# A recommendation tower on one core: sums for pairs of batch tiles past stationary weights, pair features re-laid in three blocks, late buffers in the weight-load slots

## The chip, the cores and the metric

One NeuronCore of one Trainium2 chip runs the whole program. Its engines have queues of their own and meet through semaphores: PE (TensorE, matmuls), ACT (ScalarE), DVE (VectorE), POOL (GpSimd, here the gathers) and SP (SyncE, here nearly all other DMAs). The metric is the time of one execution on the device in microseconds.

## The reference

For 512 samples, 27 embedding rows of 128 values are looked up, one in each of 27 tables. The input of the first layer is these 27 x 128 values, the 351 products of two different rows of a sample, and 16 dense features. Three layers follow, with relu after the first two:

```python
e = jnp.stack([tbl_0[ids[:, 0]], ..., tbl_26[ids[:, 26]]], axis=1)   # (512, 27, 128)
interactions = jnp.einsum('bfd,bgd->bfg', e, e)
z = jnp.concatenate([e.reshape(B, -1), interactions[:, _TRIU_I, _TRIU_J]], axis=1)
h = jnp.concatenate([z, dense_ctx], axis=1)          # (512, 3823)
h = jnp.maximum(h @ W_top1 + b_top1, 0.0)            # (512, 512)
h = jnp.maximum(h @ W_top2 + b_top2, 0.0)            # (512, 256)
y = h @ W_top3                                       # (512, 1)
```

All of it is float32. A float32 operand of a large sum is split in two parts, a rounded "hi" and a rest "lo", and a product is made of three matmuls: hi times hi, hi times lo, lo times hi.

## The kernel before

The 512 samples are four tiles of 128. The 27 features are nine groups of three. `SEQ` lists 36 steps, a tile and a group each; all engines run through it in this order. The tables of 24 features are gathered: POOL issues one indirect DMA for each feature and tile (L277), 96 in all, into six slots of `rows`. The last three features (group `GX`) come from small tables by one-hot matmuls on PE (L481): DVE builds the one-hot columns (L383) and PE looks up for all 512 samples; this is done in the first steps.

A step of a gathered group: PE turns its three [sample, value] tiles into [value, sample] (L469, three banks in turn). ACT copies them sample by sample into `emb_sm` (L293) and makes `emb_hi` (L298), DVE makes `emb_lo` (L368). Then `sum_feature` (L491) adds the group to the first layer: for each feature three matmuls with the embeddings stationary and 512 columns of `w_hi` or `w_lo` moving. PE is given its sums one step after the turns, and at the end holds back eleven features (`HELD`).

The weights come over SP (L237) into five slots `w_raw`, in the order of `SPLITS`; ACT makes `w_hi` (L306) and DVE `w_lo` (L373), in turns between the steps. A slot is free for the next load when its `w_lo` is done.

When all groups of a tile are through, `interact` (L522) makes the products of its rows, 512 small matmul instructions a tile in two halves; the halves of a tile stand one and two steps after its last group. DVE copies them from PSUM to `dots` (L392). To turn them, SP writes `dots` to a scratch tensor in DRAM in four blocks (L208) and reads each block back as rows of pairs (L215, `z`), with the dense features beside them (L247). For the last tile ACT's queue issues half of these. DVE splits `z` (L403, L405), and `sum_pairs_and_dense` adds four rows of 128 pairs to the first layer (L491 again). Then ACT applies relu (L320), PE turns h1 (L544), ACT and DVE split it (L327, L415), and the second layer is twelve matmuls a tile with 256 columns (L555). DVE adds the bias, takes the maximum, multiplies by the third layer's weights and sums (L425, L427). At the very end one small matmul turns the four columns of y (L619), ACT copies them (L356), and SP stores them (L259).

## Time and profile before

| | us |
|---|---|
| median of three runs | 159.31 (158.86 to 159.49) |
| the profiled execution | 157.72 |
| its span, first to last instruction | 155.8 |
| PE busy in the span | 139.2 |
| POOL busy | 95.4 |
| DVE busy | 78.0 |
| ACT busy | 61.8 |

The span is what the trace shows; the 1.9 us around it are the same execution's start and end. Matmuls are pipelined and their records overlap, so the price of one is read from the distance of starts or from the pieces of the chain of waits, not from its record. A piece of that chain is work that nothing else hid. In the rows below a line like "x18" merges eighteen instructions of one kind.

### The profile page before, as it was taken

Reading aid. Unit: us, or ns where it says so; the run is one execution under the profiler, and the core shown is the slowest. Engines: PE = TensorE matmul, PEld = TensorE weight load, DVE = VectorE, ACT = ScalarE, POOL = GpSimd, SP = SyncE. Lnnn points to the kernel's source line nnn. Section 1 sums busy time; section 2 is a strip of 40 time slices with the busy share of each in tenths; the row PEclk is TensorE's granted clock in tenths of the full one; section 3 lists DMA queues with packets and bytes.
Section 4 is the critical chain, followed back from the end, with each engine's and each line's share of the span. In section 5 each row is a group of like instructions: output and inputs, shape, how many; then the busy total and the mean of one; then the engine's idle time right before and its main releaser. Section 6 shows DMA issues by size and latency. Waiting matters only on the chain.

```text
span 155.8 us, 3824 instructions
## 1 busy us (share of the span) xinstructions
PE 139.2 (89%) x1609; PEld 108.6 (70%) x1609; DVE 78.0 (50%) x148; ACT 61.8 (40%) x132; POOL 95.4 (61%) x103
## 2 busy tenths in 40 slices
PE   2699569998999999899999999999999995999672
PEld 1476347766888876688877888898778884878351
DVE  4999499889567856445114434133133324320312
ACT  3453356664597844542320332344104407200030
POOL 3777777777778877777777777777777740000000
PEclk9999968999999999999999999999999999999999
DMA  4855787768578885362112652121125610004300
GB/s 106 289 117 174 246 273 194 250 197 260 176 218 266 265 266 173 98 163 71 53 55 55 181 99 53 56 60 53 55 55 149 132 53 0 4 4 126 52 4 1
DMA packets 19911, 19.86 MB, mean 127 GB/s; under 512 B 10735, under 2 KB 13619, under 8 KB 19894
## 3 DMA queue, kind: packets, MB, share of 16 engines
q1 hardware_dynamic: 15566, 13.01, 28.1%
q0 software_dynamic: 3072, 6.30, 14.8%
q10 hardware_dynamic: 1256, 0.31, 0.9%
q8 instruction: 13, 0.21, 0.5%
q14 instruction: 4, 0.03, 0.1%
HBM read 17.83 MB, written 1.77 MB: 126 GB/s over the span
## 4 chain that ended last, share of the span: by engine, by line
PE 77%; DVE 9%; DMA 7%; ACT 4%; issue 2%; ACTq 0%; DVEq 0%
PE h_ps L491 48%; PE dot_ps L522 8%; PE dot_ps L481 7%; PE tr_ps L469 6%; PE h_ps L555 4%; DVE w_lo L373 3%; DMA w_raw<-tbl_dram 3%; DMA z<-scratch_dram 2%; DVE w_hi L383 2%; DMA scratch_dram<-dots 2%; DVE emb_lo L368 1%; ACT emb_sm L293 1%; DMA looked_up<-ids_t_dram 1%; PE h_ps L487 1%; ACT emb_hi L298 1%
## 5 line engine op out<-in xcount | busy, mean ns | idle before, releaser
L277 POOL DMA_INDIRECT rows<-tbl_dram,idx x96 | 94.6, 985 | 30.7 <-issue 28.4
L491 PE MATMUL h_ps<-w_hi,emb_hi 128*128 128x512 f32 x108 | 44.9, 416 | 0.3 <-DVE w_lo L373 0.3
L491 PE MATMUL h_ps<-w_hi,emb_lo 128*128 128x512 f32 x108 | 42.6, 395 | 0.0
L491 PE MATMUL h_ps<-w_lo,emb_hi 128*128 128x512 f32 x108 | 42.3, 392 | 0.0
L368 DVE TENSOR_TENSOR emb_lo<-tr_ps,emb_hi 128x384 fp32r<-128x384 f32 x32 | 17.8, 556 | 44.9 <-ACT emb_hi L298 44.8
L293 ACT ACTIVATE emb_sm<-tr_ps 128x384 f32<-128x384 f32 x32 | 17.9, 559 | 48.6 <-PE tr_ps L469 48.6
L373 DVE TENSOR_TENSOR w_lo<-w_raw,w_hi 128x512 fp32r<-128x512 f32 x39 | 25.4, 690 | 2.2 <-ACT w_hi L306 2.2
L306 ACT ACTIVATE w_hi<-w_raw 128x512 fp32r<-128x512 f32 x39 | 22.8, 632 | 8.1 <-DMA w_raw<-tbl_dram 5.3
L491 PEld LDWEIGHTS h_ps<-w_hi,emb_lo 128*128 128x128 f32 x108 | 20.3, 188 | 5.0 <-issue 0.4
L491 PEld LDWEIGHTS h_ps<-w_hi,emb_hi 128*128 128x128 f32 x108 | 20.3, 188 | 4.1 <-DVE emb_lo L368 0.7
L491 PEld LDWEIGHTS h_ps<-w_lo,emb_hi 128*128 128x128 f32 x108 | 20.4, 189 | 3.4
L469 PE MATMUL tr_ps<-ident,rows 128*128 128x128 f32 x96 | 16.3, 280 | 0.0
L298 ACT ACTIVATE emb_hi<-tr_ps 128x384 fp32r<-128x384 f32 x32 | 15.4, 482 | 0.0
L522 PEld LDWEIGHTS dot_ps<-emb_sm 128*32 128x32 f32 x1024 | 11.2, 109 | 5.5 <-issue 4.5
L469 PEld LDWEIGHTS tr_ps<-ident,rows 128*128 128x128 f32 x96 | 12.2, 143 | 3.6 <-issue 0.5
L522 PE MATMUL dot_ps<-emb_sm 128*32 128x27 f32 x1024 | 13.5, 195 | 1.2 <-issue 0.7
L320 ACT ACTIVATE w_raw<-h_ps 128x256 f32<-128x256 f32 x8 | 2.6, 381 | 26.4 <-PE h_ps L491 26.4
L481 PE MATMUL dot_ps<-w_hi 128*128 128x512 f32 x12 | 6.6, 617 | 4.8 <-DVE w_hi L383 4.8
L392 DVE COPY dots<-dot_ps 128x432 f32<-128x432 f32 x8 | 4.8, 602 | 8.9 <-PE dot_ps L522 8.9
L383 DVE TENSOR_SCALAR w_hi<-h_ps,table_row 128x512 fp32r<-128x512 f32 x12 | 8.3, 744 | 1.0 <-PE h_ps L487 1.0
L481 PEld LDWEIGHTS dot_ps<-w_hi 128*128 128x128 f32 x12 | 3.1, 266 | 7.8 <-DVE w_hi L383 7.3
L383 DVE TENSOR_SCALAR w_lo<-h_ps,table_row 128x512 fp32r<-128x512 f32 x12 | 8.3, 739 | 0.0
(53 smaller groups left out, 105.4 us busy)
## 6 DMA issues: line engine op xcount, KB each, us to landing
w_raw<-w_emb_dram SPq DMA_DIRECT2D x27, 256.0 KB, 3.0
w_raw<-tbl_dram SPq DMA_DIRECT2D x6, 256.0 KB, 3.5
rows<-tbl_dram,idx POOLq DMA_INDIRECT x96, 2.7
w_raw<-w_rest_dram SPq DMA_DIRECT2D x4, 256.0 KB, 3.0
scratch_dram<-dots SPq DMA_DIRECT2D x4, 176.0 KB, 2.6
w_raw<-w_dram SPq DMA_DIRECT2D x2, 256.0 KB, 3.8
scratch_dram<-dots SPq DMA_DIRECT2D x3, 112.0 KB, 2.8
scratch_dram<-dots SPq DMA_DIRECT2D x4, 80.0 KB, 2.5
```

Of the source, the lines that this page charges most:

```text
L277: nc.gpsimd.indirect_dma_start(out=rows[:, i % ROW_SLOTS, c, :], out_offset=None, in_=tables[f][:, :], in_offset=bass.IndirectOffsetOnAxis ...
L293: nc.scalar.activation(dst, values(n).rearrange("p f b -> p b f"), ACT.Copy).then_inc(emb_sm_ready, 1)
L298: nc.scalar.activation(emb_hi[:, n % SPLIT_SLOTS, :, :], values(n), ACT.Copy).then_inc(hi_ready, 1)
L306: nc.scalar.activation(split_home(i, w_hi), raw_home(i), ACT.Copy).then_inc(w_hi_ready, 1)
L368: nc.vector.tensor_tensor(emb_lo[:, n % SPLIT_SLOTS, :, :], values(n), emb_hi[:, n % SPLIT_SLOTS, :, :].bitcast(fp32), ALU.subtract).then_ ...
L373: nc.vector.tensor_tensor(split_home(i, w_lo), raw_home(i), split_home(i, w_hi).bitcast(fp32), ALU.subtract).then_inc(w_lo_ready, 1)
L383: nc.vector.tensor_scalar(out=ones(q), in0=id_ps[c][:], scalar1=table_row[:, k:k + 1], scalar2=None, op0=ALU.is_equal).then_inc(ones_built, 1)
L469: last = nc.tensor.transpose(tr_ps[i % TR_BANKS][:, c * P:(c + 1) * P], rows[:, i % ROW_SLOTS, c, :], ident[:])
L481: mm = nc.tensor.matmul(look_ps[c][:], (w_lo if low else w_hi)[:, W0 + half, v], ones(q), start=k == 0 and not low, stop=k == VC - 1 and low)
L491: return nc.tensor.matmul(h1_ps[t % 2][:], lo if m == 2 else hi, (w_lo if m == 1 else w_hi)[:, w, :], start=start and m == 0, stop=stop an ...
L522: last = nc.tensor.matmul(dot_ps[h][QUAD * j:QUAD * (j + 1), i * F:(i + 1) * F], emb_sm[:, t % SM_SLOTS, b:b + QUAD], emb_sm[:, t % SM_SLO ...
L555: return nc.tensor.matmul(h2_ps[:, 0:H2], (h1t_lo if m == 2 else h1t_hi)[:, c, :], (w_lo if m == 1 else w_hi)[:, NW + c // 2, v], start=c ...
```

## The change

Two tiles are now summed together. `GROUPS` counts the nine groups for each of two pairs of tiles (u), `emb_hi` and `emb_lo` hold both tiles of a pair side by side, and `sum_feature` makes twelve matmuls: a 128x128 piece of the weights stationary, 256 columns of samples moving, four pieces of h1 (two banks i, two halves) times three products. So h1 comes out with its values on the partitions and the samples as columns, `transpose_h1` is gone, relu and split work on the bank itself, the second layer takes weights stationary too, and a third layer of two full-precision matmuls per pair of tiles replaces the sum on DVE and the turn of y.

The order of steps has 34 entries: the tiles of a pair alternate group by group, the looked-up group counts once for both tiles, and the last two groups of the first tile come before those of the second. `SUMS` says how many features PE sums in each step. Both halves of an interaction follow directly in the step of the tile's last group. The pairs' sums, second and third layer of the first pair of tiles stand in steps 22, 23 and 24, those of the second pair at the end, behind the last interaction and five features.

Of the pairs, feature f is kept with the thirteen that follow it, cyclically: three blocks of nine features instead of four. `dots` is stored in two halves of 64 partitions, two DMAs each (the first thirteen features are written a second time behind the others), and read back in twelve DMAs a tile, one for each block and quarter of the samples. The dense features come in two DMAs. For the last tile SP issues the first half, ACT the second.

Eight slots hold weight loads instead of five, three slots of embeddings instead of six (each for two tiles), two turning banks instead of three; `dots`, `z`, `h2` and `y` lie in the load slots once all weights are split. The order of loads is new (`W_ORDER`), with fewer one-hot columns built ahead.

The core of the diff:

```diff
-TR_BANKS = 3
-W_SLOTS = 5
-SPLIT_SLOTS = 6
-SM_SLOTS = 2
+TR_BANKS = 2
+W_SLOTS = 8
+SPLIT_SLOTS = 3
...
-SEQ = tuple(x for i in range(GX // 2) for x in ((0, 2 * i), (0, 2 * i + 1), (1, i)))
-SEQ = SEQ[:-1] + ((0, GX), SEQ[-1]) + tuple((1, g) for g in (4, 5, GX, 6, 7))
-SEQ += tuple((t, g) for t in (2, 3) for g in (0, 1, 2, 3, 4, 5, 6, GX, 7))
+
+ORDER = (0, 1, 2, 3, 4, 5, GX, 6, 7)
+STEPS = tuple((i, g) for g in range(6) for i in range(2)) + ((0, GX), (0, 6), (0, 7), (1, 6), (1, 7))
+GROUPS = tuple((u, g) for u in range(U) for g in ORDER)
+SEQ = tuple((2 * u + i, g) for u in range(U) for i, g in STEPS)
+N = len(SEQ)
+GROUP_OF = tuple(GROUPS.index((t // 2, g)) for t, g in SEQ)
+END = tuple(max(n for n in range(N) if GROUP_OF[n] == i) for i in range(len(GROUPS)))
...
-HELD = 11
+
+
+SUMS = (0, 1, 1, 1) + (2, 1) * 5 + (1, 1, 1) + (2, 2, 2) + (2, 1) * 4 + (2, 2, 2, 1, 2, 0)
+SUMMED = tuple(sum(SUMS[:n_ + 1]) for n_ in range(N))
 FIRST_HALF = 1
-BETWEEN = 3
...
+KD = (F - 1) // 2
+NZ = 3
+FR = F // NZ
+PAIRS = FR * KD
...
-        def store_dots(queue, r):
-            a, e = BLOCKS[r]
-            queue.dma_start(scratch[r], dots[:, a:e, :].rearrange("p g i -> p (g i)")).then_inc(dots_stored[r], 16)
-
-        def load_block(queue, r):
-
-            a, e = BLOCKS[r]
-            pairs, w = e * (e - a), (e - a) * QUAD
-            src = bass.AP(tensor=scratch[r].tensor, offset=0, ap=[[QUAD, pairs], [QUAD * w, 4], [1, QUAD]])
-            queue.dma_start(z[ROW0[r]:ROW0[r] + pairs, r, :].rearrange("p (j i) -> p j i", j=4),
-                            src).then_inc(z_loaded[r // 2], 16)
...
+        def store_dots(queue, t, q):
+
+            v = slice(q * P // 2, (q + 1) * P // 2)
+            queue.dma_start(scratch[t % 2, v, 0:F * QUAD], dots[v, :, :].rearrange("p g i -> p (g i)")).then_inc(dots_stored[q], 16)
+            queue.dma_start(scratch[t % 2, v, F * QUAD:], dots[v, 0:KD, :].rearrange("p g i -> p (g i)")).then_inc(dots_stored[q], 16)
+
+        def load_pairs(queue, t, r, j):
+
+            w = (F + KD) * QUAD
+            src = bass.AP(tensor=scratch.tensor, offset=((t % 2) * P + j * QUAD + r * FR) * w + (r * FR + 1) * QUAD,
+                          ap=[[w + QUAD, FR], [QUAD, KD], [1, QUAD]])
+            queue.dma_start(z[0:PAIRS, r, t % 2, j * QUAD:(j + 1) * QUAD], src).then_inc(z_loaded[t % 2][r], 16)
...
             for t in range(T):
-                if t > 0:
-                    sp.wait_ge(z_ready, 2 * t)
-                sp.dma_start(z[1:AUX, NZ - 1, :], dense_t[:, t * P:(t + 1) * P]).then_inc(dense_loaded, 16)
+                if t >= 2:
+                    sp.wait_ge(z_ready, NZ * (t - 1))
+                for r, row, first, many in DENSE:
+                    sp.dma_start(z[row:row + many, r, t % 2, :],
+                                 dense_t[first:first + many, t * P:(t + 1) * P]).then_inc(dense_loaded[t % 2], 16)
                 sp.wait_ge(dots_copied, 2 * (t + 1))
-                if t > 0:
-                    for h in range(2):
-                        sp.wait_ge(z_loaded[h], 32 * t)
-                mine = range(NZ) if t < T - 1 else (0, 2)
-                for r in mine:
-                    store_dots(nc.sync, r)
-                for r in mine:
-                    sp.wait_ge(dots_stored[r], 16 * (t + 1))
-                    load_block(nc.sync, r)
-            sp.wait_ge(y_t_ready, 1)
-            sp.dma_start(out, y_t).then_inc(out_stored, 16)
+                if t >= 2:
+                    for r in range(NZ):
+                        sp.wait_ge(z_loaded[t % 2][r], 64 * (t // 2))
+                mine = range(2) if t < T - 1 else range(1)
+                for q in mine:
+                    store_dots(nc.sync, t, q)
+                for q in mine:
+                    sp.wait_ge(dots_stored[q], 32 * (t + 1))
+                for r in range(NZ):
+                    for q in mine:
+                        load_pairs(nc.sync, t, r, 2 * q)
+                        load_pairs(nc.sync, t, r, 2 * q + 1)
...
+            def split_h1t_hi(u):
+                if u > 0:
+                    act.wait_ge(h2_done, 2 * u)
+                for i in range(2):
+                    act.wait_ge(h1_done, 2 * u + i + 1)
+                    nc.scalar.activation(h1t_hi[:, i, :], h1_ps[u][i][:], ACT.Relu).then_inc(h1t_hi_ready, 1)
...
             act.wait_ge(dots_copied, 2 * T)
-            for h in range(2):
-                act.wait_ge(z_loaded[h], 32 * (T - 1))
-            store_dots(nc.scalar, 1)
-            store_dots(nc.scalar, 3)
-            act.wait_ge(z_ready, 2 * (T - 1))
-            for r in (1, 3):
-                act.wait_ge(dots_stored[r], 16 * T)
-                load_block(nc.scalar, r)
-            finish_h1(T - 1)
-            split_h1t_hi(T - 1)
-            act.wait_ge(y_t_done, 1)
-            nc.scalar.activation(y_t, tr_ps[0][0:T, 0:P], ACT.Copy).then_inc(y_t_ready, 1)
+            for r in range(NZ):
+                act.wait_ge(z_loaded[1][r], 64)
+            store_dots(nc.scalar, T - 1, 1)
+            act.wait_ge(dots_stored[1], 32 * T)
+            for r in range(NZ):
+                load_pairs(nc.scalar, T - 1, r, 2)
+                load_pairs(nc.scalar, T - 1, r, 3)
+            split_h1t_hi(1)
+            finish_h2(1)
+            finish_y(1)
...
+            def split_z(t):
+                dve.wait_ge(dense_loaded[t % 2], 32 * (t // 2 + 1))
+                if t >= 2:
+                    dve.wait_ge(h1_done, 2)
+                for r in range(NZ):
+                    dve.wait_ge(z_loaded[t % 2][r], 64 * (t // 2 + 1))
+                    nc.vector.tensor_copy(z_hi[:, r, t % 2, :], z[:, r, t % 2, :]).then_inc(z_hi_ready, 1)
+                    dve.wait_ge(z_hi_ready, NZ * t + r + 1)
+                    nc.vector.tensor_tensor(z_lo[:, r, t % 2, :], z[:, r, t % 2, :],
+                                            z_hi[:, r, t % 2, :].bitcast(fp32), ALU.subtract).then_inc(z_ready, 1)
...
+            def split_h1t_lo(u):
+                if u > 0:
+                    dve.wait_ge(h2_done, 2 * u)
+                for i in range(2):
+                    dve.wait_ge(h1t_hi_ready, 2 * u + i + 1)
+                    nc.vector.scalar_tensor_tensor(out=h1t_lo[:, i, :], in0=h1_ps[u][i][:], scalar=0.0,
+                                                   in1=h1t_hi[:, i, :].bitcast(fp32), op0=ALU.max,
+                                                   op1=ALU.subtract).then_inc(h1t_ready, 1)
...
             copy_dots(T - 1)
-            split_z(T - 1, 0)
-            split_z(T - 1, 1)
-            split_h1t_lo(T - 1)
-            finish(T - 1)
+            split_z(T - 2)
+            split_z(T - 1)
+            split_h1t_lo(1)
+            finish_h2(1)
...
-            def product(t, m, hi, lo, w, start, stop):
-
-                return nc.tensor.matmul(h1_ps[t % 2][:], lo if m == 2 else hi, (w_lo if m == 1 else w_hi)[:, w, :],
-                                        start=start and m == 0, stop=stop and m == 2)
+            def product(u, i, half, m, w, hi, lo, start, stop):
+
+
+                q = 2 * i + half
+                return nc.tensor.matmul(h1_ps[u][i][:, half * PB:(half + 1) * PB],
+                                        (w_lo if m == 1 else w_hi)[:, w, q * P:(q + 1) * P], lo if m == 2 else hi,
+                                        start=start and m == 0 and half == 0, stop=stop and m == 2 and half == 1)
...
-                for m in range(3):
-                    last = product(t, m, emb_hi[:, n % SPLIT_SLOTS, c, :], emb_lo[:, n % SPLIT_SLOTS, c, :],
-                                   g * GF + c, n == FIRST[t] and c == 0, False)
+                hi = emb_hi[:, s % SPLIT_SLOTS, c, :, :].rearrange("p t b -> p (t b)")
+                lo = emb_lo[:, s % SPLIT_SLOTS, c, :, :].rearrange("p t b -> p (t b)")
+                for i in range(2):
+                    for half in range(2):
+                        for m in range(3):
+                            last = product(u, i, half, m, g * GF + c, hi, lo, c == 0 and g == ORDER[0], False)
                 last.then_inc(feature_summed, 1)
...
-            def sum_pairs_and_dense(t):
-                if t == 0:
+            def sum_pairs_and_dense(u):
+                if u == 0:
                     pe.wait_ge(w_lo_ready, DONE["w", NW - 1])
-                for h in range(2):
-                    pe.wait_ge(z_ready, 2 * t + h + 1)
-                    for r in (2 * h, 2 * h + 1):
-                        for m in range(3):
-                            last = product(t, m, z_hi[:, r, :], z_lo[:, r, :], F + r, False, r == NZ - 1)
+                for i in range(2):
+                    for r in range(NZ):
+                        if i == 0:
+                            pe.wait_ge(z_ready, NZ * (2 * u + 1) + r + 1)
+                        hi = z_hi[:, r, :, :].rearrange("p t b -> p (t b)")
+                        lo = z_lo[:, r, :, :].rearrange("p t b -> p (t b)")
+                        for half in range(2):
+                            for m in range(3):
+                                last = product(u, i, half, m, F + r, hi, lo, False, r == NZ - 1)
                     last.then_inc(h1_done, 1)
...
-            def transpose_h1(t):
-                if t > 0:
...
-                        last = nc.tensor.transpose(h1t_ps(t, h)[:, c * P:(c + 1) * P], h1[:, q * P:(q + 1) * P], ident[:])
-                    last.then_inc(h1t_done, 1)
...
+                if u == 0:
+                    pe.wait_ge(dots_copied, 4)
+
+                def part(c, m, x, start, stop):
+                    v = slice(c % 2 * H2 + m * P, c % 2 * H2 + (m + 1) * P)
+                    h = slice(c % 2 * PB, (c % 2 + 1) * PB)
+                    return nc.tensor.matmul(h2_ps[m][:, 0:PB], (w_lo if x == 1 else w_hi)[:, NW + c // 2, v],
+                                            (h1t_lo if x == 2 else h1t_hi)[:, c // 2, h], start=start, stop=stop)
+
+                for i in range(2):
+                    pe.wait_ge(h1t_hi_ready, 2 * u + i + 1)
+                    for c in (2 * i, 2 * i + 1):
+                        for m in range(2):
+                            part(c, m, 0, c == 0, False)
+                            part(c, m, 1, False, False)
+                    pe.wait_ge(h1t_ready, 2 * u + i + 1)
+                    for m in range(2):
+                        for c in (2 * i, 2 * i + 1):
+                            last = part(c, m, 2, False, c == 3)
+                        if i == 1:
+                            last.then_inc(h2_done, 1)
+
+            def third_layer(u):
+                for m in range(2):
+                    pe.wait_ge(h2_ready[m], u + 1)
+                    last = nc.tensor.matmul(y_ps[0:1, 0:PB], w3_sb[:, m:m + 1], h2[:, m, :], start=m == 0, stop=m == 1)
+                last.then_inc(y_done, 1)
...
-                for h in range(2):
-                    if after(n, 1 + h) is not None:
-                        if n == LAST[0] + 1:
-                            pe.wait_ge(pads_ready, 1)
-                        interact(after(n, 1 + h), h)
...
-                if after(n, 8) is not None:
-                    second_layer(after(n, 8))
+                for q in range(built(n - 2), built(n - 1)) if n else ():
+                    for low in (False, True):
+                        look_up(q, low)
+                if after(n, 0, range(T - 1)) is not None:
+                    if n == LAST[0]:
+                        pe.wait_ge(pads_ready, 1)
+                    for h in range(2):
+                        interact(after(n, 0, range(T - 1)), h)
+                if n == LAST[1] + 6:
+                    sum_pairs_and_dense(0)
+                if n == LAST[1] + 7:
+                    second_layer(0)
+                if n == LAST[1] + 8:
+                    third_layer(0)
             for k in range(summed, summed + FIRST_HALF):
                 sum_feature(k)
-            interact(T - 1, 0)
-            for k in range(summed + FIRST_HALF, summed + FIRST_HALF + BETWEEN):
+            for h in range(2):
+                interact(T - 1, h)
+            for k in range(summed + FIRST_HALF, GF * len(GROUPS)):
                 sum_feature(k)
-            interact(T - 1, 1)
-            for k in range(summed + FIRST_HALF + BETWEEN, N * GF):
-                sum_feature(k)
-            sum_pairs_and_dense(T - 1)
-            transpose_h1(T - 1)
-            second_layer(T - 1)
-            pe.wait_ge(y_ready, T)
-            nc.tensor.matmul(tr_ps[0][0:T, 0:P], y[:], ident[:], start=True, stop=True).then_inc(y_t_done, 1)
+            sum_pairs_and_dense(1)
+            second_layer(1)
+            third_layer(1)
```

## Rows read from the trace of the kernel before

**Rows 1.** The page, part 4: shares of the chain that ended last.

```profile
PE 77%; DVE 9%; DMA 7%; ACT 4%; issue 2%; ACTq 0%; DVEq 0%
```

**Rows 2.** Busy time by stretch; columns: stretch, length, engines' busy us (instructions), granted clock.

```profile
91.00:140.00 49.00, 47.12 (x722) 38.57 (x721) 15.63 (x36) 15.27 (x36) 27.25 (x29) 1.00 0.23 58
```

**Rows 3.** The chain in order of time, middle; columns: start us, us, what.

```profile
35.55 1.39 PE dot_ps L481 x4
...
49.89 4.13 PE h_ps L491 x18
54.02 0.33 PE tr_ps L469 x3
...
103.77 1.43 PE h_ps L555 x12
```

**Rows 4.** Timeline of POOL, and line 277's time from issue to landing.

```profile
41.45 0.94 POOL L277 DMA_INDIRECT rows<-tbl_dram,idx  x1 [0.31 <-issue]
...
88.38 0.94 POOL L277 DMA_INDIRECT rows<-tbl_dram,idx  x1 [0.30 <-issue]
...
125.85 0.94 POOL L277 DMA_INDIRECT rows<-tbl_dram,idx  x1 [0.31 <-issue]
...
DMA to landing us min/median/max: 2.5/2.7/4.3
```

**Rows 5.** The chain in order of time, its end.

```profile
139.56 0.62 DVE dots L392
...
140.20 2.73 DMA scratch_dram<-dots
...
143.40 3.49 DMA z<-scratch_dram
...
147.24 0.44 DVE z_lo L405
...
152.60 0.44 DVE h L425
...
153.55 0.40 PE tr_ps L619 x2
...
153.97 0.27 ACT w_raw L356
```

**Rows 6.** Timeline of PE, the longest idle time; and the page's clock, in tenths, 40 slices.

```profile
20.88 0.71 PE L481 MATMUL dot_ps<-w_hi 128*128 128x512 f32 x1 [3.28 <-DVE w_hi L383]
...
PEclk9999968999999999999999999999999999999999
```

**Rows 7.** Timeline of PE, halves of interactions.

```profile
63.41 0.26 PE L522 MATMUL dot_ps<-emb_sm 128*32 128x27 f32 x7 [0.67 <-issue]
...
114.26 1.94 PE L522 MATMUL dot_ps<-emb_sm 128*32 128x27 f32 x128
...
134.56 1.29 PE L522 MATMUL dot_ps<-emb_sm 128*32 128x27 f32 x128
```

**Rows 8.** Groups by line and shape; columns: shapes, count, busy us, mean ns, idle before.

```profile
L373 DVE TENSOR_TENSOR w_lo<-w_raw,w_hi 128x512 fp32r<-128x512 f32 x39 | 25.4, 690 | 2.2 <-ACT w_hi L306 2.2
L306 ACT ACTIVATE w_hi<-w_raw 128x512 fp32r<-128x512 f32 x39 | 22.8, 632 | 8.1 <-DMA w_raw<-tbl_dram 5.3 <-DMA w_raw<-w_emb_dram 2.8
```

**Rows 9.** Timeline of SP's queue: what it issues, and for how long.

```profile
58.28 0.43 SPq L242 DMA_DIRECT2D w_sb<-w_dram  x1
58.76 0.43 SPq L247 DMA_DIRECT2D z<-dense_t_dram  x1
...
117.20 2.77 SPq L208 DMA_DIRECT2D scratch_dram<-dots  x4
120.28 2.08 SPq L215 DMA_DIRECT2D z<-scratch_dram  x4
```

**Rows 10.** Line 215 alone: ns min/median/max of one issue, first and last start.

```profile
L215 SPq DMA_DIRECT2D z<-scratch_dram x14: 251/378/781, 67.1 to 143.3; - x14
```

**Rows 11.** Timeline of DVE, the last tile's first split.

```profile
145.09 0.29 DVE L403 CAST z_hi<-z 128x256 fp32r<-128x256 f32 x1 [4.92 <-DMA z<-scratch_dram]
```

## What I predicted

> **What bounds the kernel now.** I read the chain of waits first: TensorE (PE) carries 77% of the chain that ended last [rows 1]. The busy time by stage says the same: from 91 to 140 us PE is busy for 47.1 of 49.0 us [rows 2]. Next come PE's pieces inside the chain. Eighteen products of 512 columns take 4.13 us, 0.230 us each; the three turns of a gathered group add 0.33 us [rows 3]. So a step of the old loop (three features of one tile) costs 2.40 us. Then the gathers on POOL: one every 1.25 us, so a group of three every 3.75 us, landing about 2.7 us after the third is issued; the last is issued at 125.85, so the last group lands near 128.6 [rows 4]. PE is a few microseconds behind that stream at the end: no step of PE can pull the last group earlier than 128.6. Last, the end of the chain: from the last copy of the pair products (139.56) the time goes through two DMAs, a split, and the layers, 16 us with little PE work [rows 5].
>
> **Part 1: the sums.** Before, 324 feature products have 512 columns and the embeddings stationary. After, 648 have 256 columns (two tiles at once) and the weights stationary. No product of that shape stands in the sums of before, but the second layer has it: 256 columns, new weights each time, twelve in 1.43 us, 0.119 us each [rows 3]. A feature for two tiles is then 12 x 0.119 = 1.43 us against 2 x 0.69 = 1.38 us: 27 x 2 features cost 2.6 us more in all. I take 0.119; the nearest other price is half of a 512-column product, 0.115.
> The Trainium skill (TensorE: Matmul & The Clock Gate, Back-to-back issue gap) gives N/2.4 + 2.5 ns, 109 ns for 256 columns. The rows are above that at both sizes, by 14 ns at 512 and 10 at 256; an estimate by it makes a feature 1.31 us.
>
> **Part 2: what leaves PE.** The sixteen turns of h1 go, 0.11 us each by the turns of a group [rows 3], 1.8 us. Pair rows come as three blocks instead of four: 48 products of 512 become 72 of 256, 11.0 to 8.6 us. Sum of parts 1 and 2: +2.6 - 1.8 - 2.4 = -1.6 us, and a third layer of two matmuls per pair of tiles comes on PE: one full-precision product of 128 columns took 0.40 us in two pieces [rows 5], so I take 1.0 us for two of 256 columns (0.8 to 1.6). PE's total hardly moves. What moves is where the work stands: the pair sums and layers of two tiles, 36 + 24 matmuls = 4.28 + 2.86 us, now stand once in the middle and once after everything else.
>
> **Part 3: the start.** Eight load slots and a new order of weights take away a stall: PE idled 3.28 us until 20.88 [rows 6], behind a table that waited for a slot. I cost this at nothing, and a few microseconds of new lag at nothing too, because both are swallowed: between step 9 (its third gather issued at 41.45, landing near 44.2) and step 22 (88.38, landing 91.1) [rows 4] there are 46.9 us, and PE's work there is 19 features (27.2), twelve groups of turns (4.2) and two tiles' interactions (at most 8: a half took 1.9 us, once with a further gap of 0.67 [rows 7]), 39.4 us. In the lookup steps before it the lookups add two pairs of matmuls, 1.39 us [rows 3], to 0.33 + 1.5 x 1.43: 3.9 us against 3.75, about in step with the gathers. So up to 7 us of lag is gone by step 22 and PE waits there for the gather of 91.1. Two turning banks instead of three make a turn wait for the split of two groups before: ACT and DVE need 1.5 us for that, a step of PE is at least 1.76, so it is covered; uncovered it would be under 1 us a step.
>
> **Part 4: step 22 to the last interaction.** From 91.1: step 22 is 0.33 + two features 2.85 + pair sums of tiles 0 and 1 4.28; step 23 is 0.33 + 1.43 + second layer 2.86; step 24 is 0.33 + 2.85 + third layer 1.0; steps 25 to 30 are 1.76, 3.18, 1.76, 3.18, 2.85, 3.18; step 31 is 1.76, then the interaction of tile 2. PE reaches that at 125.05, never waiting for a gather. ACT and DVE stop in their order at steps 22 to 24 for the layers of tiles 0 and 1; what is queued behind is the next group's split, which PE wants a step later, and a feature (1.43) plus turns cover the 0.63 + 0.69 us [rows 8]. DVE's wait at step 20 for tile 1's pairs delays only the split of step 21, wanted at 98.6.
> Both halves of an interaction now follow each other. Halves took 1.29 to 1.94 us, one with 0.67 of gap in which PE waited for nothing shown [rows 7]; back to back I take 1.8 each, 3.6 a tile, with 2.6 and 4.9 as ends. Tile 2 ends at 128.65, its products are copied (0.64 [rows 5]) at 129.3. Then 0.48 + 2.85 + 0.33 + 1.43 + 3.6: tile 3 ends at 137.35 and is copied at 138.0, against 140.18 before. That is 2.2 us gained.
>
> **Part 5: SP's queue, where it is lost.** A tile's pairs went out in four DMAs and back in four. Now it is four and twelve, and a dense tile is two. Before, a set of four stores took 2.77 us to issue and four loads 2.08 [rows 9]; two unwaited ones start 0.48 apart [rows 9]; one load took 0.25 to 0.78, median 0.38 [rows 10]. I take 0.47 a load, with 0.25 and 0.6 as ends. Behind tile 2's copy (129.3) SP issues four stores (last one starting 1.85 later), waits for it to land (2.5; 2.73 in the chain [rows 5]), issues twelve loads (5.6) and the dense pair of tile 3 (0.85): free at 140.2. Tile 3 was ready at 138.0, and its first half's stores, on SP, wait 2.2 us for the queue. The half on ACT's queue does not. Stores land at 143.1, six loads take until 145.3 to start the last, 2.1 to land (before, stores landed at 142.93 and the first loads behind them were in DVE's hands at 145.09 [rows 5, 11]), then a split: half the columns of 0.29 + 0.44 [rows 5, 11], with gaps 0.55: last block ready at 147.95, where before it was 147.7 [rows 5]. The gain of part 4 is used up.
> The Trainium skill speaks against the halves (DMA: Bandwidth & Descriptors, Rules for kernel authors): two transfers of disjoint partition halves share the same engines, so one of 128 partitions is to be used. Here they double the issues, 0.95 us per tile on SP; with whole stores the sum would end 0.95 us earlier.
>
> **Part 6: the end.** PE has five features (7.15) after tile 3: until 144.5, then idle until the first block at 146.1. From 147.95: six products with their start 0.75, eighteen for the other half of h1 2.14, second layer 2.86 (the activation and the subtraction of 512 columns, 1.4, lie beside it), drain 0.17, bias and maximum 0.46, third layer 1.0, copy 0.40, and output 1.56 (153.97 + 0.27 to the end of the span [rows 5]). That is 9.4 us where before took 8.1: the pair of tiles has twice the work here, less the turns. The end is at 157.3, against 155.8: +1.5 us. The profiled execution (157.72, span 155.8) is 1.6 under the median of the three runs; carried over, 159.31 + 1.5 = 160.8.
>
> **Rivals.**
> (a) SP keeps up. If a load issues in 0.25 to 0.33 instead of 0.47 [rows 10], eighteen of them on the path save 2.5 to 4; ACT's half, with six loads of its own, then sets the end, near 154.8: 158.3, faster. It decides below about 0.34 us a load. For it: the smallest rows, with more than four times the pieces per load. Against: unwaited issues of any size are 0.48 apart.
> (b) Interactions starve. Two halves in a row meet the 0.67 gap every time, 4.9 instead of 3.6 for tile 2: 162.1.
> (c) PE's clock falls to 1.2 GHz in the idle stretch before the last pair sums. It was granted a low share only after the 3.28 us idle [rows 6]; the idle time here is 1.6. If SP is later, idle grows to 3 and more, and work of 3 us at half speed costs 1.5 to 3: 163.
> (d) Products of 256 columns cost less in a long stream. The two sizes, 0.230 and 0.119, fit 0.111 for the columns and 0.008 beside them [rows 3]; if the 0.008 hides, 252 products before the end of tile 2's interaction and 48 behind the last block save 2.4 us: 158.4, just faster. Against: the burst of twelve, which shows it in each. By the gap of the Trainium skill (TensorE: Matmul & The Clock Gate) it would be 157.9; the trace does not agree with that gap at either size.
> (e) They cost more. A turn takes 0.11 us for 128 columns, where a quarter of a 512-column product is 0.058 [rows 3]: 0.05 beside the columns. Should as much stand beside 256 columns in a long stream, 300 x 0.05 = 15 us: 176. The burst of twelve shows nothing of it.
>
> **How the numbers follow.** Forecast 50%, with its own range 159.3 to 162.6 from the ends of the interactions and the third layer; (a) 21%, (b) 13%, (c) 9%, (d) 5%, (e) 2%. The range 157.6 to 164.0 takes (a), (b), (c) and most of (d). A measurement of this kernel tells about 0.5% from no change, 158.5 and 160.1. Faster: (d) and two thirds of (a), 20%. Within: the rest of (a) and the lower part of the forecast, 22%. Slower: 58%.
>
> **What the profile after would show.** Twelve products of 256 columns in 1.43 us; PE waiting for gathers before step 22 and not after; the last interaction ending near 137; SP's loads of tile 2 running past the copy of tile 3, so that the stores on SP start 2 us after those on ACT; 9.4 us from the last split to the end. The forecast is wrong if those stores start together, or if PE still waits for gathers near 120.

## The result and the profile after

The changed kernel takes 180.62 us in the median of four runs (177.86 to 182.01), beside 159.09 (157.88 to 159.49) for the kernel before: a ratio of 1.126 [1.111, 1.140]. The forecast was 160.8, the top of its range 164.0. Ratios here leave out runs over 1.5% above the fastest of their kernel, and the profiled execution, 182.01 with a span of 180.2, is such a run. Its stages are compared with the forecast's, whose span was 157.3, so 22.9 us are to be found; the spans of the other three runs are 176.0 to 179.6, so up to 4 us of them differ from run to run.

The page first, part 4 (shares of the chain that ended last, by engine and by line) and the granted clock in 40 slices:

```profile
PE 40%; SPq 20%; DMA 17%; POOL 11%; issue 8%; DVE 2%; ACT 1%; DVEq 0%
...
PEclk9999699999999999987999957999999699998589
```

Where PE held 77% of the chain [rows 1], it now holds 40, and SP's queue, which was not in the chain, holds 20. Besides the start the clock falls at four places (slices 18, 24, 32 and 37, and what follows them); before it fell only at the start [rows 6]. Busy time by stretch (columns as in [rows 2]):

```profile
91.00:112.00 21.00, 15.37 (x113) 14.69 (x112) 3.90 (x10) 3.67 (x8) 15.82 (x18) 0.84 0.29 73
112.00:140.00 28.00, 27.33 (x417) 26.26 (x416) 7.20 (x12) 10.12 (x22) 11.94 (x13) 1.00 0.13 35
140.00:180.20 40.20, 28.50 (x478) 26.45 (x477) 7.82 (x20) 3.87 (x8) 0.00 (x0) 0.87 0.21 43
```

From 91 to 140 PE was busy for 47.1 us of 49 [rows 2]; now it stands idle for 5.6 of 21 us about the first pair sums and for 11.7 of 40 at the end, both at a clock below one. Who it waits for, over the whole run (columns: who waits for whom, us in total, times, longest):

```profile
PE h_ps L508 <- DVE z_lo L419: 11.6, 4, 6.0
PE dot_ps L541 <- issue: 8.2, 5, 2.2
PE tr_ps L484 <- DMA rows<-tbl_dram,idx: 6.3, 5, 2.7
```

Two new waits: 11.6 us for the split pairs (z), and 8.2 us inside the interactions (L541) in which PE waits for nothing shown. The first leads to SP's queue. The line of the twelve loads alone (ns min/median/max of one issue), and SP's timeline from the copy of tile 2's products:

```profile
L221 SPq DMA_DIRECT2D w_raw<-scratch_dram x42: 737/737/1654, 76.1 to 167.0; - x42
...
143.21 0.50 SPq L213 DMA_DIRECT2D scratch_dram<-w_raw  x1
143.75 0.77 SPq L214 DMA_DIRECT2D scratch_dram<-w_raw  x1
144.56 0.60 SPq L213 DMA_DIRECT2D scratch_dram<-w_raw  x1
145.20 0.60 SPq L214 DMA_DIRECT2D scratch_dram<-w_raw  x1
147.95 9.81 SPq L221 DMA_DIRECT2D w_raw<-scratch_dram  x12
157.81 1.47 SPq L252 DMA_DIRECT2D w_raw<-dense_t_dram  x2
159.44 0.51 SPq L213 DMA_DIRECT2D scratch_dram<-w_raw  x1
```

A load takes 0.74 us to issue and, with the gaps, 0.82 (twelve in 9.81): twice the median of before [rows 10] and above my upper end of 0.6. Tile 3's first half of stores goes out at 159.44, 16.2 us after tile 2's copy; ACT's half of the same tile went at 154.22.

The second wait, in the timeline of PE for tile 2, and what the DMAs did from 136 to 143 us (page part 3 for that stretch):

```profile
137.42 1.91 PE L541 MATMUL dot_ps<-emb_sm 128*32 128x27 f32 x200
141.55 0.97 PE L541 MATMUL dot_ps<-emb_sm 128*32 128x27 f32 x56 [2.22 <-issue]
...
DMA packets 2, 0.03 MB, mean 5 GB/s; under 512 B 0, under 2 KB 0, under 8 KB 0
## 3 DMA queue, kind: packets, MB, share of 16 engines
q8 instruction: 2, 0.03, 2.5%
```

In the middle of the second half PE stands still for 2.22 us, and the only transfers of those 7 us are two packets of instructions. The 0.67 of [rows 7] was the small form of this.

Last, the end of the chain, from the first block of the second pair of tiles (columns as in [rows 5]):

```profile
166.79 7.21 PE h_ps L508 x36
174.00 2.61 PE dot_ps L569 x22
176.63 0.48 ACT w_raw L337
...
177.16 1.04 PE dot_ps L588 x4
```

### The profile page after: what moved, and what is told of

Same layout as the page of the kernel before. It is cut to its first block, busy times and chain, and to the rows that moved or that the text cites. A ratio compares the mean times of both kernels' runs of the same rounds, so it can differ in the third digit from the quotient of the medians.

```text
span 180.2 us, 4494 instructions
## 1 busy us (share of the span) xinstructions
PE 143.6 (80%) x1947; PEld 131.7 (73%) x1947; DVE 74.6 (41%) x138; ACT 59.6 (33%) x120; POOL 96.3 (53%) x103
## 4 chain that ended last, share of the span: by engine, by line
PE 40%; SPq 20%; DMA 17%; POOL 11%; issue 8%; DVE 2%; ACT 1%; DVEq 0%
PE h_ps L508 24%; SPq L221 16%; POOL rows L286 11%; DMA scratch_dram<-w_raw 8%; DMA rows<-tbl_dram,idx 5%; PE dot_ps L496 5%; PE dot_ps L541 4%; PE tr_ps L484 4%; PE dot_ps L569 3%; DMA w_raw<-scratch_dram 2%; SPq L213 2%; SPq L252 1%; DMA idx<-ids_dram 1%; PE dot_ps L588 1%; SPq L214 1%
## 5 line engine op out<-in xcount | busy, mean ns | idle before, releaser
L508 PE MATMUL h_ps<-emb_hi,w_hi 128*128 128x256 f32 x216 | 64.6, 299 | 1.8 <-DVE emb_lo L379 1.8
L508 PE MATMUL h_ps<-emb_hi,w_lo 128*128 128x256 f32 x216 | 61.7, 285 | 1.4 <-issue 1.4
L508 PE MATMUL h_ps<-emb_lo,w_hi 128*128 128x256 f32 x216 | 61.5, 285 | 0.0
L508 PEld LDWEIGHTS h_ps<-emb_hi,w_hi 128*128 128x128 f32 x216 | 42.2, 195 | 2.3 <-DVE emb_lo L379 2.2
L508 PEld LDWEIGHTS h_ps<-emb_hi,w_lo 128*128 128x128 f32 x216 | 42.2, 195 | 1.6 <-issue 1.6
L508 PEld LDWEIGHTS h_ps<-emb_lo,w_hi 128*128 128x128 f32 x216 | 42.1, 195 | 0.0
L541 PE MATMUL dot_ps<-emb_sm 128*32 128x27 f32 x1024 | 13.2, 198 | 8.6 <-issue 8.2
L541 PEld LDWEIGHTS dot_ps<-emb_sm 128*32 128x32 f32 x1024 | 11.4, 111 | 10.4 <-issue 9.5
L484 PEld LDWEIGHTS tr_ps<-ident,rows 128*128 128x128 f32 x96 | 11.7, 148 | 9.9 <-DMA rows<-tbl_dram,idx 5.1
L508 PE MATMUL h_ps<-z_hi,w_hi 128*128 128x256 f32 x24 | 9.4, 392 | 11.6 <-DVE z_lo L419 11.6
L508 PEld LDWEIGHTS h_ps<-z_hi,w_hi 128*128 128x128 f32 x24 | 6.4, 266 | 12.9 <-DVE z_lo L419 11.7
L417 DVE CAST z_hi<-w_raw 128x128 fp32r<-128x128 f32 x12 | 3.0, 254 | 24.4 <-DMA w_raw<-scratch_dram 24.4
L407 DVE COPY w_raw<-dot_ps 128x432 f32<-128x432 f32 x8 | 4.8, 599 | 16.3 <-PE dot_ps L541 11.0
```

What stands on the lines that cost most here:

```text
L484: last = nc.tensor.transpose(tr_ps[i % TR_BANKS][:, c * P:(c + 1) * P], rows[:, i % ROW_SLOTS, c, :], ident[:])
L508: return nc.tensor.matmul(h1_ps[u][i][:, half * PB:(half + 1) * PB], (w_lo if m == 1 else w_hi)[:, w, q * P:(q + 1) * P], lo if m == 2 els ...
L541: last = nc.tensor.matmul(dot_ps[h][QUAD * j:QUAD * (j + 1), i * F:(i + 1) * F], emb_sm[:, t % 2, b:b + QUAD], emb_sm[:, t % 2, b:b + F], ...
```

## The experiments

**Theory A**: the price of the loads on SP's queue is the loss. Each set of twelve holds the queue for some 10 us, the first pair sums wait for z of tile 1, and tile 3's stores wait behind tile 2's loads. **Theory B**: the two halves of an interaction in a row starve PE of instructions, which costs 2 us a tile, and the idle time lowers the clock. Other rivals are named where they come up. The numbered runs share their runs of before: e1 to e4 (159.41 in the median), e5 to e7 (159.16), e8 and e9 (159.63), e10 (160.18).

**e1: pairs in four blocks, as before.** Everything else of the change stays. (Two fewer load slots and one fewer gather slot make room.)

```diff
-            src = bass.AP(tensor=scratch.tensor, ..., ap=[[w + QUAD, FR], [QUAD, KD], [1, QUAD]])
-            queue.dma_start(z[0:PAIRS, r, t % 2, j * QUAD:(j + 1) * QUAD], src)...
+            src = bass.AP(tensor=scratch[r].tensor, ..., ap=[[QUAD, pairs], [QUAD * w, 4], [1, QUAD]])
+            queue.dma_start(z[ROW0[r]:ROW0[r] + pairs, r, t % 2, :].rearrange("p (j i) -> p j i", j=4), src)...
```

> Undoes one part of the changed kernel: the pairs go as before in four blocks, four stores and four loads a tile, and one dense load (with six load slots and five gather slots, to fit). Theory A (SP's queue, where a load of the changed kernel takes 0.74 to 0.78 us to issue, twelve a tile, sets both the wait before the first pair sums and the end): the time from a tile's copy to SP's queue free falls from 16 to 19 us to about 8, PE's waits for z before the first pair sums (6 us and more, part of it at the low clock) go, the end shortens by about 7: span 163 to 168. Theory B (what costs is that the two halves of an interaction follow each other, PE starves for instructions for 2 us in each and the clock falls): the gaps stay, span 175 or more.

164.76 us (164.18 to 165.35), 1.033 [1.017, 1.048]: 15.9 of the 21.5 us are gone, with 24 products more on PE. The same line of the loads, and SP's timeline for tiles 2 and 3:

```profile
L217 SPq DMA_DIRECT2D w_raw<-scratch_dram x14: 253/385/697, 72.1 to 147.3; - x14
...
136.02 2.44 SPq L210 DMA_DIRECT2D scratch_dram<-w_raw  x4
138.50 1.96 SPq L217 DMA_DIRECT2D w_raw<-scratch_dram  x4
140.51 0.44 SPq L248 DMA_DIRECT2D w_raw<-dense_t_dram  x1
144.87 0.81 SPq L210 DMA_DIRECT2D scratch_dram<-w_raw  x2
```

The queue is free at 140.95 and waits for tile 3; its stores go out on SP and ACT at the same moment. The pair sums (98.75 to 104.38) wait for nothing. The gaps in the interactions stay: PE's wait in that line is 7.8 us in five. A is the larger part; B is not touched.

**e2: the halves of an interaction one step apart**, in the changed kernel.

```diff
-                    for h in range(2):
-                        interact(after(n, 0, range(T - 1)), h)
+                for h in (1, 0):
+                    if after(n, h, range(T - 1)) is not None:
+                        interact(after(n, h, range(T - 1)), h)
```

> Only the second half of each interaction is put one step later, behind that step's sums (for the last tile behind one more feature). Theory A: the copies come at most 2 us earlier and the queue behind them is as long as before, span 175 to 179. Theory B: the gaps of about 2 us in each tile fall to 0.3 and the low clock after them goes, 170 or less.

182.18 us (181.90 to 182.47), 1.142 [1.127, 1.156]: no gain. The spans, 180.1 and 180.7, lie just above theory A's 175 to 179 and far from B's 170. The wait in the interactions falls to 1.5 us, that for z rises to 16.8:

```profile
PE h_ps L508 <- DVE z_lo L419: 16.8, 4, 10.4
...
PE dot_ps L541 <- issue: 1.5, 5, 0.6
```

What PE gains ahead of the queue it waits for behind it. B alone, as the cause of the result, falls.

**e3: the first pair's sums and layers four steps later**, so that tile 1's loads have time.

```diff
-                if n == LAST[1] + 6:
+                if n == LAST[1] + 10:
```

(and likewise the steps of the second and third layer, and of the split of z).

> The pair sums, second and third layer of the first two tiles stand four steps later (26 to 28 in place of 22 to 24), and DVE's split of their pairs too. Theory A: PE has its sums while SP still loads, the wait of 6 us and the low clock after it go, the queue of the last two tiles stays: span 170 to 173. Theory B: nothing but noise, 178 to 181.

175.09 us (174.81 to 175.37), 1.097 [1.083, 1.111], with spans of 173.5 and 173.0, at the top of theory A's 170 to 173. The sums now wait for nothing (110.62 to 114.8), so the wait in the middle is cured; the one at the end is not. Tile 3's stores start at 153.46, 16.8 us after tile 2's, against 16.2. Why only a part of the middle's loss comes back shows in e7.

**e4: the same twelve loads, read with one stride** (117 rows in one run instead of nine runs of thirteen).

```diff
-                           ap=[[w + QUAD, FR], [QUAD, KD], [1, QUAD]])
+                           ap=[[QUAD, PAIRS], [1, QUAD]])
```

> The twelve loads of a tile read 117 rows of pairs with one stride in place of nine runs of thirteen, so the wrong pairs are summed; number, bytes and destination stay. If the pattern of two strides is what makes a load take 0.74 us to issue, it falls to about 0.45, the queue of a tile to 11 us, and the span to about 165. If it is the load of 117 rows as such, 0.74 and the span stay.

167.11 us (166.52 to 167.71), 1.047 [1.032, 1.063].

```profile
L221 SPq DMA_DIRECT2D w_raw<-scratch_dram x42: 304/378/1463, 77.0 to 152.7; - x42
...
146.32 0.45 SPq L213 DMA_DIRECT2D scratch_dram<-w_raw  x1
146.33 0.50 ACTq L213 DMA_DIRECT2D scratch_dram<-w_raw  x1
```

Bytes, pieces (117 of 128 bytes) and the number of loads are those of the changed kernel; only the pattern of the source differs (and with it four DMA packets a load, 192 in all, which e5 has as well), and the median of an issue falls from 0.737 to 0.378 us. PE no longer waits for z, and tile 3's two halves of stores start together: at this price the queue is off the path. What still separates e4 from before is not the queue; PE's stops that wait for nothing shown are 9.4 us here. At that price, inside my range of 0.25 to 0.6, the kernel lands 3 us above the top of the range that I gave, and 13.5 below the changed one.

**e5: thirteen runs of nine.** Rows and weights in the same new order.

```diff
-                           ap=[[w + QUAD, FR], [QUAD, KD], [1, QUAD]])
+                           ap=[[QUAD, KD], [w + QUAD, FR], [1, QUAD]])
```

> The same loads, each read as thirteen runs of nine pieces instead of nine runs of thirteen (rows and weights in the same new order). If the price of a load's issue goes with the number of engines that it is spread over, or with the runs, it leaves 0.74 us by at least 0.15 and the time moves by about 18 loads x 0.15 = 2.7 us or more (172 to 178, or above 184). If it is the second stride as such, whatever its count, the issue stays at 0.70 to 0.78 us and the time at 178 to 182.

183.29 us in the median, 1.149 [1.136, 1.161].

```profile
L221 SPq DMA_DIRECT2D w_raw<-scratch_dram x42: 771/772/1619, 78.4 to 170.8; - x42
```

0.772 us instead of 0.737, inside the window that I had set for "the second stride as such"; four more runs add 0.035. So the step from 0.38 to 0.74 comes with the second stride, and the number of runs behind it hardly matters. It is a second stride over the rows: the loads of e1 have two strides as well, one over the rows and one over the quarters of a row, on both sides, with 432 to 504 pieces of 128 bytes, and take 0.385. What about the second stride costs the time these runs do not show: e4's source is also one unbroken piece of DRAM, and like e1's it has the shape of its destination (here one run of 117 rows), which a source of nine or thirteen runs has not. The time is 1.3 us above what I had allowed for that case.

**e6: e1 and e2 together.**

> Pairs in four blocks as in e1, and the second half of each interaction one step later. Theory A with B behind it (the queue is paid first; then PE sets the end and the stalls in the interactions count, about 9 us of them in the chain of e1, of which three or four lie before the last tile 1 group and part is filled elsewhere): 157 to 160 us, the gaps inside a half under 0.7. Rival: the stalls belong to the doubled rate of TensorE instructions and only spread into other places, as they did with the halves apart in e2: 163 to 165.5.

161.60 us (160.15 to 163.04), 1.011 [0.999, 1.022]: no difference from before that these runs show, and 3 us less than e1 (2.2% by the ratios, whose intervals overlap a little). I had expected 157 to 160; it lies between that and the rival's 163 to 165.5. The halves of tile 2 in PE's timeline, and its waits:

```profile
126.30 1.82 PE L533 MATMUL dot_ps<-emb_sm 128*32 128x27 f32 x128
...
131.26 1.29 PE L533 MATMUL dot_ps<-emb_sm 128*32 128x27 f32 x128
...
PE h_ps L500 <- issue: 1.7, 1, 1.7
...
PE dot_ps L533 <- issue: 0.8, 1, 0.8
```

The stops that wait for nothing shown fell from 9.2 us in e1 to 2.5, but not to gaps under 0.7: 0.84 us in tile 3's last half and 1.72 behind it are left. The same edit that gave nothing in e2 gives this here. B is real and was hidden behind A. It is also the run with the forecast's own dates: pair sums from 94.6 (forecast 94.3), tile 2's interaction from 126.3 (125.05).

**e7: e6 with the sums four steps later**, as in e3.

> As e6, and pair sums, second and third layer of the first pair of tiles four steps later. With the queue out of the way these sums waited for nothing in e1, so moving them gives nothing: within 0.7 us of e6. If z still came late for them, it would be 2 us and more faster than e6.

167.15 us (166.25 to 167.52), 1.050 [1.041, 1.060]: a miss, 5.5 us slower than e6, where I expected no difference. Its chain in order of time:

```profile
103.03 0.94 POOL rows L278
...
104.28 2.54 DMA rows<-tbl_dram,idx
...
107.41 8.48 PE h_ps L500 x72
```

In e6 the chain leaves the gathers at 66.6 and is nearly all PE's from there on; here it follows the gathers until 107. PE turns the rows of step 26 at 106.86, only 4.1 us before e6 does (110.99), and has 9.4 us of sums and layers still to do, 5.6 of them for the 48 products. In e6 that work fills time in which PE would otherwise wait for gathers. So e3's edit earned in the queue and lost here.

**e8: e6 with the copy of a tile's products behind the next split on DVE, and two features between the last halves.**

> As e6, with VectorE's copy of a tile's products one step later in its order (behind the next group's split) and two features instead of one between the halves of the last tile. If the end of e6 is TensorE's, stalls and all: the 1.1 us that it waited there for emb_lo behind that copy goes, and of the stalls of 0.84 and 1.72 us up to one: 158.5 to 160.6, 1 to 3 us less than e6. If the pairs of the last tile set the end of e6, their copy comes no earlier and the time stays within 0.6 us of e6.

162.86 us (161.98 to 164.55), 1.030 [1.022, 1.038]: a miss, no faster than e6. From PE's timeline at the end:

```profile
141.17 0.26 PE L533 MATMUL dot_ps<-emb_sm 128*32 128x27 f32 x7 [1.49 <-issue]
147.69 0.46 PE L500 MATMUL h_ps<-z_hi,w_hi 128*128 128x256 f32 x1 [1.82 <-DVE z_lo L411]
```

The stall came back seven products before the end of the last half; the copy behind it came a microsecond later than in e6, PE waited 1.82 for z, and the clock was granted at half until 151.27. Where a stall falls is not chance: counted in the order of PE's records in the trace, e6's two and the last two of e8 stand at the same instructions, numbers 3521 and 3777, and the edit only moved other work there (see the last section).

**e9: e4 and e2 together.**

> Three blocks with the one-stride loads of e4 (117 rows read in one run, so wrong pairs are summed: the right pairing is left out), and the second half of each interaction one step later. If a load of 0.42 us on the queue still makes tile 3's first half late: stores of tile 2 near 133.5, queue free near 144.4, last block near 152.5, end of the span near 162, time 162 to 165. If three blocks at this price are off the path and TensorE sets the end as in e6: 24 products less than e6, 2.8 us, time 157.5 to 159.5.

169.56 us in the median of four runs (166.73 to 171.73), above the 162 to 165 of the queue's case. SP's timeline in the run of 169.86:

```profile
140.99 7.74 SPq L221 DMA_DIRECT2D w_raw<-scratch_dram  x12
...
149.61 0.45 SPq L213 DMA_DIRECT2D scratch_dram<-w_raw  x1
```

The queue wins again over TensorE: tile 3's stores on SP start 5 us later than I reckoned and 6.75 after ACT's (142.86), and PE's longest wait for z is 6.7 us. Two of the twelve loads took 1.6 to 1.7 us to issue, so the set cost 7.74 us here and not 5.0. By an estimate from these rows, twelve at 0.42 and the dense pair would have left the queue free near 146.9, still 4 us behind ACT's stores: three blocks read in twelve loads are too dear on one queue once PE is early.

**e10: the kernel before, both halves in a row.** The only edit, so B by itself.

```diff
-BETWEEN = 3
+BETWEEN = 0
...
-                    if after(n, 1 + h) is not None:
+                    if after(n, 1) is not None:
...
-                        interact(after(n, 1 + h), h)
+                        interact(after(n, 1), h)
```

> The kernel before, with one edit: both halves of an interaction follow each other directly (also those of the last tile). If the stall belongs to two halves in a row, every second half shows one gap of 1.5 to 2.5 us; TensorE is the bound from 91 us on, so tiles 2 and 3 pay, 3.0 to 4.5 us together, and the time is 161.5 to 164. If it belongs to products of 256 columns, with their doubled rate of instructions, the gaps stay at or below 0.9 and the time within 0.8 us of before.

165.41 us in the median of four runs (162.49 to 166.51), where before took 160.18 (158.30 to 162.31): slower by 5 us in the medians and by 4 between the fastest, and above theory B's 161.5 to 164, in which only the lowest of the four lies. In the profile of that one the last tile's halves:

```profile
139.77 1.66 PE L522 MATMUL dot_ps<-emb_sm 128*32 128x27 f32 x171
143.43 0.93 PE L522 MATMUL dot_ps<-emb_sm 128*32 128x27 f32 x85 [1.99 <-issue]
...
PE dot_ps L522 <- issue: 5.1, 4, 2.0
```

5.1 us of stalls where before had 0.7, with products of 512 columns (1.44, 1.26, 0.42 and 1.99 in the four second halves). The stall belongs to the halves in a row and not to the narrower products.

## Why the prediction was wrong, point by point

The direction was right and so was the place: SP's queue behind tile 2, with tile 3's first half late on SP and not on ACT. The size was wrong by 22.9 us. By the forecast's own steps:

| step of the prediction | forecast | measured | difference |
|---|---|---|---|
| PE reaches the first pair sums (part 4) | 94.3 | 99.15 | +4.9 |
| 36 pair products done (part 4) | 4.28 later | 12.48 later | +8.2 |
| from there to tile 2's interaction | 26.5 | 25.9 | -0.6 |
| tile 2's interaction | 3.6 | 5.06 | +1.5 |
| its copy to tile 3's stores on SP (part 5) | 10.9 | 16.2 | +5.3 |
| those stores to the last block (part 5) | 7.75 | 10.4 | +2.7 |
| last block to the end (part 6) | 9.4 | 10.35 | +0.95 |

The table adds up to 22.9. (The copy of tile 2's products, between the fourth row and the fifth, took about 0.65 us, as forecast.)

Neither of the two signs that I had named for a wrong forecast appeared: the stores of tile 3 did not start together (5.2 us apart), and PE did not wait for gathers near 120. Both test the place of the loss and not its size.

**The step that failed is the price of a load in part 5**, 0.47 us with ends of 0.25 and 0.6; it measured 0.74 to issue, 0.82 with the gaps. I had bounded it by loads of one stride and by issues of other kinds, and the trace had 781 ns as the longest of the old loads [rows 10]: that was the row to take as the upper end. The nine runs of thirteen stood in the diff, and I counted pieces and bytes and not that their rows need two strides; e4 and e5 show that this makes the difference. Rival (a) had the right lever, 0.34 us as the point that decides, but I gave it chances on the cheap side only. The rival with a load at 0.8 was missing. Even my own upper end of 0.6, 2.3 us more for eighteen loads, was not in the forecast's own range of 159.3 to 162.6, which has the ends of the interactions and the third layer alone. Twelve at 0.35 more are 4.2 us of the 5.3, and six are 2.1 of the 2.7 in the row below.

**What I left out with it** was as large: part 4 took the pairs of tiles 0 and 1 as ready at step 22. Tile 1's loads stand behind tile 0's on the queue. In the trace tile 0's set of loads took 10.7 us and tile 1's 9.8, 9.2 more than two sets at 0.47 (5.6 each), and tile 1's last block was ready at 106.8: without them near 97.6, about when PE wanted it. I had priced the queue at one tile and not at the two in a row. Of the 8.2 us, 0.93, 2.10 and 2.60 are waits. About 2 of the rest is the clock: the last 24 products took 4.82 us, 0.20 each. The three rows of the queue (+8.2, +5.3, +2.7) add up to 16.2 us; e1 gave back 15.9 and e4 13.5.

**The interactions (part 4, rival b).** 3.6 us a tile was too low; it was 5.06, just above my upper end of 4.9. The same stalls in tiles 0 and 1, for which part 3 allowed at most 8 us and which took 5.5 and 6.0, with 1.40 more behind the first, are most of the 4.9 us in the first row: e6, without them, meets the forecast at 94.6. I had taken the 0.67 for a rare event though it stood in one half of eight with work between the halves. Rival (b) said 162.1; e1, which has B without A, took 164.8.

**The clock (rival c)** came true in two places. At the end PE was without work for 5.99 us, then granted half until 172.1, and 36 pair products took 7.21 us. But the later blocks came only meanwhile, so the end was 0.95 us longer and not 1.5 to 3. In the middle, behind the waits for z, it cost about 2 (24 products in 4.82 us instead of 2.86).

**What held.** Twelve products of 256 columns take 1.37 to 1.42 us in a long stream (forecast 1.43; rival (d) needs 1.33), the second layer 2.81 (2.86), the third 0.95 to 1.04 (1.0): rivals (d) and (e) fall. From the end of the first pair sums to tile 2's interaction the forecast of 26.5 us is off by 0.6. PE waits for gathers up to 61.5 and not behind it; that it would wait at step 22 was wrong, since the stalls had made it late. In e6 the sums past stationary weights, the turns that went and the new third layer cost about 1% (2.2 at most by the interval), much as part 2 reckoned: "PE's total hardly moves".

The Trainium skill (DMA: Bandwidth & Descriptors, Issuing engines are not separate DMA queues) calls the time that a sequencer takes to initiate a DMA usually small relative to the DMA itself. The trace does not agree for this shape: issuing a load takes 0.74 us, where the last of tile 1's twelve lands 2.20 us after its issue begins (103.81), and the twelve hold the queue for 9.82 us.

The halving of the stores into two partition ranges, which the forecast priced at 0.95 us a tile, was not tried by itself.

## What to carry to other kernels

Price a DMA that is issued many times by its access pattern and not by its bytes: count the strides of both sides, take the dearest row in the trace as the upper end, and multiply by all that stand on the same queue, the tile before included. When a queue or a stall sits behind another, undoing one part shows nothing (e2) or too little (e3); undo them together (e6) before calling one harmless. Put wider work between runs of hundreds of small products (e6, e10). Work that fills a wait for gathers is free only where it stands (e7).

## What the runs showed of the hardware

- Issuing a load of 117 pieces of 128 bytes took 0.378 us with a source of one stride, 0.737 with two (nine runs of thirteen) and 0.772 with thirteen runs of nine; on ACT's queue 0.76 instead of 0.74.
- Two halves of an interaction in a row (256 small products, 512 instructions with their weight loads) made PE stand still in the second half, in both kernels: for 1.24 to 2.30 us in 23 of the 24 second halves of the changed kernel, e1, e3, e4, e5 and e10, for 0.42 in the other. For tile 2 nothing but two packets of instructions was on the DMA engines (136 to 143 us). Such stops, with those just behind an interaction, come to 6.2 to 9.6 us in these runs; with a feature's products between the halves to 0.7 to 4.3, the longest 1.72.
- These stops have fixed places. Counted in the order of PE's records in the trace (a product and its weight load are two), 44 of the 45 stops of 0.5 us and more that wait for nothing shown, in all twelve traces, lie whole multiples of 256 instructions apart, and each of the 44 ends 1.2 to 1.6 us after a packet of 16384 bytes of instructions has landed. The Trainium skill (Runtime: NRT & Kernel Launch, Instruction fetch mechanics) says that instructions come in blocks of 256 and that the cost of crossing one is mostly hidden. The distance of 256 agrees; hidden the cost is not for two halves in a row. That the fetch is the cause is read from these places and packets; no run changed the fetch by itself.
- The clock was granted at 1.2 GHz in four stretches of the changed kernel after its start: 79.9 to 83.4 (a stop of 1.83 us in an interaction ended at 79.8), 103.8 to 110.7 (stops of 2.10 and 2.60, for z), 141.4 to 144.8 (2.22, an interaction) and 165.3 to 172.1 (5.99, for z). Behind the stops of 1.77 and 1.81 that ended at 67.2 and 152.3 it stayed at 2.4. The length of a stop does not decide it alone: in e1 the clock stayed at 2.4 behind one of 2.30 (ended at 134.57), in e10 it was at 1.2 from 61.3 to 68.2 behind one of 1.44 (ended at 60.67).
